# Score operands of an attention block as two rounded 4-byte parts, even and odd heads on two row halves of the array

**Profiler page.** One profiled execution on the slowest core, in us unless ns is written; L12 is line 12 of the kernel. 1 busy time (PEld: TensorE's weight loads), 2 busy tenths in 40 slices (PEclk: granted clock), 3 DMA queues, 4 the chain that ended last, 5 costly groups with the idle time before them and its releaser, 6 DMA issues. The chain is left out here.

```text
span 918.7 us, 12597 instructions
## 1 busy us (share of the span) xinstructions
PE 710.5 (77%) x4360; PEld 396.4 (43%) x4361; DVE 595.5 (65%) x1484; ACT 397.5 (43%) x784; POOL 194.6 (21%) x163
## 2 busy tenths in 40 slices
PE   0748788978989889879789887999774268988950
PEld 0424444644544433345334223423213257977940
DVE  6347566665577767467957876887714257788753
ACT  0203544544533656443455555466372034453430
POOL 7512112210202201013111101310214222232235
PEclk9859989989998999998899999899796579999985
DMA  9680900720750180084019107900000235363367
GB/s 269 208 151 2 207 1 1 171 38 1 131 94 1 52 156 1 3 162 96 13 47 152 27 1 155 253 31 1 24 24 0 93 138 185 119 245 140 133 207 227
DMA packets 63575, 91.06 MB, mean 99 GB/s; under 512 B 6880, under 2 KB 54368, under 8 KB 60960
## 3 DMA queue, kind: packets, MB, share of 16 engines
q1 hardware_dynamic: 59936, 85.88, 36.9%
q0 software_dynamic: 1536, 4.20, 1.4%
q10 hardware_dynamic: 2048, 0.27, 0.2%
HBM read 62.80 MB, written 27.26 MB: 98 GB/s over the span
## 5 line engine op out<-in xcount | busy, mean ns | idle before, releaser
L599 ACT ACTIVATE prob<-ps 128x512 f32<-128x512 f32 (+3 forms) x512 | 250.7, 519 | 255.7 <-PE ps L755 140.5
L1024 DVE TENSOR_REDUCE mx<-ps 128x1 f32<-128x512 f32 (+3 forms) x512 | 281.0, 583 | 93.7 <-PE ps L737 54.7
L734 PE MATMUL ps<-kst,qst 96*128 96x512 bf16 (+3 forms) x512 | 178.4, 364 | 38.8 <-DVE mx L1024 30.4
L753 PE MATMUL ps<-qst,kst 98*128 98x512 bf16 (+3 forms) x512 | 181.6, 359 | 29.3 <-ACT prob L599 18.7
L753 PEld LDWEIGHTS ps<-qst,kst 98*128 98x128 bf16 x512 | 50.6, 100 | 178.7 <-ACT prob L599 113.8
L769 PE MATMUL ps<-prob,v 128*32 128x512 f32 (+3 forms) x1024 | 123.6, 557 | 4.7 <-ACT pv_sb L666 3.5
L734 PEld LDWEIGHTS ps<-kst,qst 96*128 96x128 bf16 x512 | 52.8, 103 | 75.4 <-DVE mx L1024 45.3
L553 POOL TENSOR_TENSOR parts<-rem,parts 128x512 bf16<-128x512 f32 x32 | 37.0, 1158 | 223.6 <-ACT parts L619 223.6
L356 POOL TENSOR_TENSOR w_lo<-w_raw,w_hi 128x1024 fp32r<-128x1024 f32 x18 | 43.5, 2438 | 134.2 <-ACT w_hi L624 134.2
L684 ACT ACTIVATE h_all<-ps 128x256 f32<-128x256 f32 (+1 forms) x64 | 28.0, 438 | 76.9 <-PE ps L886 76.9
L538 POOL TENSOR_TENSOR xb<-xb,rows_sb 128x256 f32<-128x256 f32 x32 | 22.2, 725 | 173.3 <-DVE xn L983 173.3
(11 more groups left out here) (128 smaller groups left out, 1112.0 us busy)
## 6 DMA issues: line engine op xcount, KB each, us to landing
spill<-parts SPq DMA_DIRECT2D x32, 384.0 KB, 2.7
w_raw<-in_wi SPq DMA_DIRECT2D x10, 1024.0 KB, 6.0
w_raw<-in_wo_e SPq DMA_DIRECT2D x10, 1024.0 KB, 7.9
qst<-spill SPq DMA_DIRECT2D x16, 384.0 KB, 5.9
qst<-spill SPq DMA_DIRECT2D x48, 128.0 KB, 6.9
kst<-spill SPq DMA_DIRECT2D x16, 384.0 KB, 6.9
kst<-spill SPq DMA_DIRECT2D x48, 128.0 KB, 7.6
dsp<-disp SPq DMA_DIRECT2D x11, 512.0 KB, 6.8
```

The lines of the kernel that those rows point to most:

```text
L599: act.activation(prob[:, kt, h, q0:S], e_bank[n % N_E][:, q0:S], ACT.Exp, scale=SCALE).then_inc(e_done, 1)
L734: mm = pe.matmul(dst[:, o:o + w], qst[p][0:SROWS, h, qt * P:(qt + 1) * P], kst[p][0:SROWS, h, 0:w], start=True, stop=True)
L753: mm = pe.matmul(dst[:, q0:S], kst[p][0:XROWS, h, kt * P:(kt + 1) * P], qst[p][0:XROWS, h, q0:S], start=True, stop=True)
L1024: i = dve.tensor_reduce(mx[:, JOBS.index(j) % 2, hh, qt:qt + 1], s_bank[k % N_S][:, o:o + w], AX_X, ALU.max)
```

**Starting point.**

| what | before |
|---|---|
| time, median of 3 (lowest to highest) | 909.73 us (909.23 to 921.19) |
| the profiled execution: its time, its span | 920.51 us, 918.7 us |
| PE busy over the span | 710.5 us (77%) |
| PEld busy | 396.4 us (43%) |
| DVE busy | 595.5 us (65%) |
| ACT busy | 397.5 us (43%) |
| POOL busy | 194.6 us (21%) |
| granted TensorE clock, mean of the span | 0.895 |

**Reference program.**

```python
x = x + self_attention(layernorm(x))            # rotary q and k, causal mask
x = x + cross_attention(layernorm(x), ctx_768)  # 512 keys of width 192
x = x + moe(layernorm(x))                       # top-1 of 8 experts, capacity 512

# both attentions, for each head of 16:
scores = jnp.einsum('bhqd,bhkd->bhqk', q, k) / 4
attn = softmax(scores)          # self: causal
ctx = jnp.einsum('bhqk,bhkd->bhqd', attn, v)
```

**Change tried.** q and k are now split into two parts: one rounded to the 4-byte type float32r, and the remainder, in the same type. Three products of parts are stacked (high by high, high by low, low by high): 48 rows, and 50 with the maxima. The stack of an even head lies on partitions 0 to 49, that of an odd head on 64 to 113, and so each score product takes one row half of the array. The scores run through the heads innermost, so that in cross-attention the two score products of one slot belong to heads of different parity. Each causal mask, an identity times a mask of 128 rows, becomes two products of 64 rows, on the head's row half. ACT's second cast and POOL's second subtraction are gone. The gathering DMAs (two for each part, in place of four) and the DMAs of the maxima (two for each job) are issued by POOL in place of SP and ACT. The kernel also loads its ones and bfloat16 constants by DMA, and keeps buffers of the last stage elsewhere.

```diff
-Q_PLACES = (0, 1, 0)
-K_PLACES = (1, 2, 2)
-PLACE_OF = {"q": (0, 1, 2), "k": (2, 1, 0)}
-SROWS = HD * (3 + len(Q_PLACES))
+PARITIES, HALF = 2, P // 2
+PLACE_OF = {"q": (0, 1, 0), "k": (0, 0, 1)}
+SROWS = 3 * HD
...
 XROWS = SROWS + 2
...
-AT_MAX, AT_MAX_MOVE, AT_MAX_SEND = 19, 20, 21
+AT_MAX, AT_MAX_MOVE = 19, 20
...
-S_USES = ([(h, tiles) for h in range(GH) for tiles in ((3,), (0, 2), (1,))],
-          [(h, (q,)) for h in range(GH) for q in range(T)])
+S_USES = ([(h, tiles) for tiles in ((3,), (0, 2), (1,)) for h in range(GH)],
+          [(h, (q,)) for q in range(T) for h in range(GH)])
...
-    spill = nc.dram_tensor("spill", [NPB, P, 3, S], BF16, kind="Internal")
+    spill = nc.dram_tensor("spill", [NPB, P, 3, S], F32, kind="Internal")
...
+        def stack_rows(stk, h, rows):
+
+            base = HALF * (h % PARITIES)
+            return stk[base:base + rows, h // PARITIES, :]
...
-                    sp.wait_ge(lo_ready, k + 1)
+                    hi_twice = PLACE_OF["q" if places[n][0] in qst else "k"]
+                    moved(sp, f + (n,))
                     if k >= NPB:
-                        sp.wait_ge(*sent[k - NPB])
-                    sp.dma_start(spill[k % NPB], parts[:, k % NPB, :, :]).then_inc(d_spill[k % NPB], 16)
-                if n > 0:
-                    k = cnt.split[f + (n - 1,)]
-                    stk, done, c, a = places[n - 1]
-                    sp.wait_ge(d_spill[k % NPB], 16 * (k // NPB + 1))
-                    sp.dma_start(stk[0:3 * HD, 8 * c:8 * c + 8, :], spill[k % NPB].rearrange("(h d) j n -> (d j) h n", h=8)).then_inc(done, 16)
-                    for i, j in enumerate(Q_PLACES if stk in qst else K_PLACES):
-                        sp.dma_start(stk[(3 + i) * HD:(4 + i) * HD, 8 * c:8 * c + 8, :],
-                                     spill[k % NPB, :, j, :].rearrange("(h d) n -> d h n", h=8)).then_inc(done, 16)
-                    sent.append((done, stack_full(a, f[1])))
+                        before, count = stacked[k - NPB]
+                        sp.wait_ge(before, count)
+                    pair = 0 if hi_twice[1] == 1 else 1
+                    sp.dma_start(spill[k % NPB, :, pair:pair + 2, :], parts[:, k % NPB, :, :].bitcast(F32)).then_inc(d_spill[k % NPB], 16)
+                    sp.dma_start(spill[k % NPB, :, 2 - 2 * pair, :], parts[:, k % NPB, 0, :].bitcast(F32)).then_inc(d_spill[k % NPB], 16)
...
+            for k in kst:
+                for par in range(PARITIES):
+                    at = HALF * par + SROWS
+                    pool.dma_start(k[at:at + 2, :, :].rearrange("p h s -> p (h s)"), ones).then_inc(d_ones, 16)
...
-                    pool.wait_ge(mid_ready, k + 1)
-                    pool.tensor_tensor(part(f, n - 1, 2), rem32[:, k % 2, :], part(f, n - 1, 1), ALU.subtract).then_inc(lo_ready, 1)
+                    stk, done, c, a = stack_places(f)[n - 1]
+                    pool.wait_ge(d_spill[k % NPB], 32 * (k // NPB + 1))
+                    heads = spill[k % NPB].rearrange("(h two d) j n -> two (d j) h n", two=PARITIES, d=HD)
+                    for par in range(PARITIES):
+                        pool.dma_start(stk[HALF * par:HALF * par + SROWS, 4 * c:4 * c + 4, :], heads[par]).then_inc(done, 16)
...
+            def max_job(j):
+
+                a, b, g = j
+                k = JOBS.index(j)
+                moved(pool, ("max", j))
+                for par in range(PARITIES):
+                    at = HALF * par + SROWS
+                    pool.dma_start(qst[PAR[a, b]][at:at + 2, 2 * g:2 * g + 2, :].rearrange("p h (t c) -> p (h t) c", c=P),
+                                   mrow[16 * par:16 * par + 16, k % 2, :]).then_inc(d_max[PAR[a, b]][g], 16)
...
+                elif job_at(w[1], AT_MAX_MOVE):
+                    max_job(job_at(w[1], AT_MAX_MOVE))
...
                         ins = act.activation(part(f, n, 0), bank(f + (n,)), ACT.Identity, bias=bias[:, n:n + 1])
                     ins.then_inc(hi_ready, 1)
-                if n > 0:
-                    k = cnt.split[f + (n - 1,)]
-                    moved(act, f + (n - 1,))
...
-            def max_job(j):
-
-                a, b, g = j
-                k = JOBS.index(j)
-                moved(act, ("max", j))
-                for part in range(2):
-                    act.dma_start(qst[PAR[a, b]][SROWS + part:SROWS + part + 1, GH * g:GH * g + GH, :].rearrange("p h (t c) -> p (h t) c", c=P),
-                                 mrow[16 * part:16 * part + 16, k % 2, :]).then_inc(d_max[PAR[a, b]][g], 16)
...
+            def mask(dst, h, values, *ranges):
+
+                rows = slice(HALF * (h % PARITIES), HALF * (h % PARITIES) + HALF)
+                for half, (lo, hi) in enumerate(ranges):
+                    mm = pe.matmul(dst[:, lo:hi], ident_half[rows, half, :], values[rows, half, lo:hi], start=False, stop=True,
+                                   skip_group_check=True)
+                return mm
...
                     w = (qt + 1) * P if a == 0 else S
-                    mm = pe.matmul(dst[:, o:o + w], qst[p][0:SROWS, h, qt * P:(qt + 1) * P], kst[p][0:SROWS, h, 0:w],
-                                   start=True, stop=True)
+                    mm = pe.matmul(dst[:, o:o + w], stack_rows(qst[p], h, SROWS)[:, qt * P:(qt + 1) * P],
+                                   stack_rows(kst[p], h, SROWS)[:, 0:w], start=True, stop=True)
                     if a == 0:
-                        mm = pe.matmul(dst[:, o + w - P:o + w], identb, maskqb, start=False, stop=True, skip_group_check=True)
+                        mm = mask(dst[:, o + w - P:o + w], h, maskq_half, (0, P), (HALF, P))
                     o += w
...
-                mm = pe.matmul(dst[:, q0:S], kst[p][0:XROWS, h, kt * P:(kt + 1) * P], qst[p][0:XROWS, h, q0:S], start=True, stop=True)
+                mm = pe.matmul(dst[:, q0:S], stack_rows(kst[p], h, XROWS)[:, kt * P:(kt + 1) * P],
+                               stack_rows(qst[p], h, XROWS)[:, q0:S], start=True, stop=True)
                 if a == 0:
-                    mm = pe.matmul(dst[:, q0:q0 + P], identb, maskkb, start=False, stop=True, skip_group_check=True)
+                    mm = mask(dst[:, q0:q0 + P], h, maskk_half, (0, HALF), (0, P))
...
-                dst = take(name).bitcast(BF16)
+                dst = take(name)
                 pe.wait_ge(mx_ready, k + 1)
-                filled(pe.transpose(dst[0:2 * GH * T, 0:P], nmx[:, k % 2, :, :].rearrange("p j n -> p (j n)"), identb), name)
+                filled(pe.transpose(dst[0:2 * GH * T, 0:P], nmx[:, k % 2, :, :, :].rearrange("p two j n -> p (two j n)").bitcast(F32),
+                                    identf), name)
...
                 dve.wait_ge(hi_ready, k + 1)
-                wait(dve, lo_ready, k - 1)
+                hi = part(f, n, 0).bitcast(F32)
                 if bias is None:
-                    ins = dve.tensor_tensor(rem32[:, k % 2, :], bank(f + (n,)), part(f, n, 0), ALU.subtract)
+                    ins = dve.tensor_tensor(part(f, n, 1), bank(f + (n,)), hi, ALU.subtract)
                 else:
-                    ins = dve.scalar_tensor_tensor(out=rem32[:, k % 2, :], in0=bank(f + (n,)), scalar=bias[:, n:n + 1],
-                                                   in1=part(f, n, 0), op0=ALU.add, op1=ALU.subtract)
+                    ins = dve.scalar_tensor_tensor(out=part(f, n, 1), in0=bank(f + (n,)), scalar=bias[:, n:n + 1],
+                                                   in1=hi, op0=ALU.add, op1=ALU.subtract)
                 moves(ins, f + (n,))
```

More of the change, by code:

```diff
@@ L28 @@
 SLOTS = E * CAP
-Q_PLACES = (0, 1, 0)
-K_PLACES = (1, 2, 2)
-PLACE_OF = {"q": (0, 1, 2), "k": (2, 1, 0)}
-SROWS = HD * (3 + len(Q_PLACES))
+PARITIES, HALF = 2, P // 2
+PLACE_OF = {"q": (0, 1, 0), "k": (0, 0, 1)}
+SROWS = 3 * HD
 NPB = 3
 XROWS = SROWS + 2
-C_PRE, C_MQ, C_MK, C_ID, C_REV, C_JUNK, C_COS, C_SIN = 0, 128, 256, 384, 512, 520, 524, 588
+C_ID, C_REV, C_JUNK, C_COS, C_SIN = 0, 128, 136, 140, 204
 C_ALL = C_SIN + T * HD
@@ L175, in __init__, with build @@
                     self.ring[("ot", job_at(slot, AT_OT))] = len(self.ring)
-def build(nc, x, ctxT, consts, wqkv, wo, xwq, xwkv, xwo, bq, bk, rows5, gateT, wi, wo_e, out):
+def build(nc, x, ctxT, consts, constb, ones, wqkv, wo, xwq, xwkv, xwo, bq, bk, rows5, gateT, wi, wo_e, out):
     cnt = Counts()
-    spill = nc.dram_tensor("spill", [NPB, P, 3, S], BF16, kind="Internal")
+    spill = nc.dram_tensor("spill", [NPB, P, 3, S], F32, kind="Internal")
     disp = nc.dram_tensor("disp", [SLOTS + N_TOK, D], F32, kind="Internal")
@@ L193, in two @@
             return [sem(name + "0"), sem(name + "1")]
-        cst = sb("cst", [P, C_ALL - 3 * P])
-        cosT = cst[:, C_COS - C_ID:C_COS - C_ID + T * HD].rearrange("p (t d) -> p t d", t=T)
-        sinT = cst[:, C_SIN - C_ID:C_SIN - C_ID + T * HD].rearrange("p (t d) -> p t d", t=T)
+        cst = sb("cst", [P, C_ALL])
+        cosT = cst[:, C_COS:C_COS + T * HD].rearrange("p (t d) -> p t d", t=T)
```

(100 more changed lines are left out.)

**Estimate beforehand.** The prediction took TensorE to bound the attention, with VectorE next: of an estimated 60 us off TensorE, 45 reach the end, 910 - 45 = 865 us, from 810 to 920.

**Effect.** The kernel now needs 16.7% more time.

The changed kernel takes 1066.88 us (1064.14 to 1088.93, four runs) where the kernel before takes 912.29 us beside it: a ratio of 1.1668, with a 95% interval of 1.1613 to 1.1724. It is 17% slower; 865 us was forecast.

The account below looks back on a forecast made before the run.

Parts of the forecast that it names:

- the fullest engine of the attention: Attention: of 50 us in a middle stretch TensorE is busy 45.68 us, VectorE 34.23, ScalarE 26.89.
- running even and odd heads on two row halves at once: Attention scores: overlap removes at most 0.22 us of a pair's 0.44 in each of 512 slots, 113 us.
- the net gain: Attention: after shorter causal products, masks, wider weights and unpartnered products, 60 us off TensorE, 45 reaching the end.
- a lesser risk: TensorE's clock: 0.56 where busy 16.06 us of 50, so an emptier TensorE may get less; no size or own chance.
- the causal masks for 0.05 us each: Attention on TensorE: 512 added mask products cost 0.05 us each, in the case of about 940 us; slower had chance 0.14.
- ScalarE's two DMA issues for each job: Attention: ScalarE loses 1.17 us of two DMA issues in each of 32 jobs, 37 us.
- the next bound: Attention: VectorE's maxima stay, 281.0 us in all, and VectorE bounds next, with 16 us idle in 50.
- GpSimd's queue, feared for the maxima: Attention: maxima waiting there delay each job's first transposed score, in the case of about 940 us; slower had chance 0.14.

**Why the prediction was wrong.**

The prediction said that TensorE is the fullest engine of the attention. This was right: when it lost speed, the whole kernel did.

It said that running even and odd heads on two row halves at once saves up to 0.22 us of the 0.44 us of a pair of score products, and put the net gain at 60 us of TensorE and 45 us of the end. The overlap is real, but the term was mis-sized, because the partners rarely meet: of 320 products of 48 rows and 512 columns, 71 start within 0.02 us of one of 50 rows. Where two such pairs come behind other products, the second starts 0.34 us after the first, and a product behind them 0.23 us later. The 0.34 us is a price of the 4-byte type and not of the halves: with both heads of a pair in one product of 96 or 98 rows, still in float32r, the second score product of a row came 0.34 us behind the first and the next ones 0.23 us apart, where bfloat16 needs 0.22. Its weight loads took 204 to 212 ns, those of bfloat16 100 to 103. Nothing of the 45 us reached the end.

The step that failed is the clock, and it is the main cause. The prediction took the full clock for granted where TensorE is busy, and named a lower one only as a lesser risk, for an emptier engine. TensorE did not become emptier (busy 92% of the attention, 87% before), and its granted clock there fell from 0.93 to 0.73. As TensorE is the bound of the attention, 605.0 us x 0.93 / 0.73 = 771 us would follow from the clock alone (an estimate); 754.1 us were measured. That the row halves lower it, and not the wider operands or the moved transfers, was shown from both sides. The kernel before, still in bfloat16 and with all its transfers, but contracting 48 and 50 rows in place of 96 and 98 and with its masks cut to 64 rows, took 1066.96 us, as long as the changed kernel (to 0.1 us by chance), at a clock of 0.71 in the attention. The changed kernel with both heads of a pair in one product of 96 or 98 rows went back to 949.39 us, at 0.92. That fewer rows alone lower the clock was shown too: with 66 rows, in the same form as before, the kernel took 992.78 us, and in the longest of its runs the attention took 669.8 us at 0.80; with rows of zeros added to the changed kernel, 64 in place of 48 or 50, its attention went from 754.1 to 729.1 us, and the clock from 0.73 to 0.77. How much of the fall the change between products of 64 and of 128 rows adds stays open.

The prediction took the causal masks for 0.05 us each, only by their columns. It left out that products of 64 rows and of 128 rows don't follow each other freely. In the kernel before, with its masks alone cut into 64-row products, a score of 384 columns and its mask took 0.46 us in place of 0.23 at full clock, three self-attention segments went from 216.7 to 301.2 us, and their clock from 0.94 to 0.80. With the scores cut to 48 and 50 rows as well, so that scores and masks have one form, these segments took 263.8 us, though at a clock of 0.76. In the changed kernel scores and masks have the same form too, but every projection, transpose and product with the values between the scores has the other.

It gave ScalarE's two DMA issues for each job, 37 us in all, as a gain. They did leave ScalarE, but it was not the bound: its waits ahead of the exponentials grew from 255.7 to 400.7 us. Nor did VectorE become the next bound: its waits ahead of the maxima grew from 93.7 to 196.3 us. GpSimd's queue, feared for the maxima, held TensorE up for 10.8 us in four places (2.6 us before), and is no main cause.

The float32r operands and the moved transfers without the row halves leave 949.39 us against 914.95, 4% slower. The longer weight loads, 212 ns in place of 103, are a part that the profile shows; what the rest of these 34 us is was not tested.

**What to carry to other kernels.**

Before cutting a contraction to fewer rows, or into tiles of the array, read the granted clock of the stretch and ask what the change does to it: on this kernel a product with half the rows took just as long at full clock, and TensorE then lost the full clock for much of the attention. Count also each change between products of different row form, and put products of one form next to each other. Two tiles at once pay only where both start together, which here 71 of 320 did.

**What was not expected of the hardware.**

In the changed kernel the granted clock was at 1.2 GHz for 50 us on end while TensorE was busy for 48.05 of them, so a busy engine by the profile is no proof of the full clock. Contracting fewer rows lowered it: 0.93 at 96 and 98 rows, 0.80 at 66, and 0.71 to 0.73 at 48 and 50. At 66 rows nothing else was changed; at 48 and 50 the products also had the 64-row form. The Trainium skill, TensorE: Matmul & The Clock Gate, section Part 1, ties the clock to how busy the engine has been. By the busy time of the profile the traces here don't agree: 87% busy at a clock of 0.93, 92% at 0.73. Fourteen rows of zeros (and in one of the two score products the two rows of the maxima) brought the clock of the attention from 0.73 to 0.77, so rows count that add nothing to the sum.
